# A decoder layer on one core: cross attention in three steps per unit instead of six, with new engine orders

## The diff under test

A unit now passes cross attention in three steps (LAG 2 instead of 5): stage 0 holds the input transposes and the Q, V and K products, stage 1 scores, softmax, outputs and layer norm, stage 2 the gate scores, choice, ranks and scatter. In each engine's step the parts of the three units are put in a new order. The K and V products are parted, as are the copies of Q and K and the waits and copies of the row fill; the counts in waits that guard shared banks and buffers follow the new order. No tile is added and no arithmetic is changed.

```diff
     W = TG * P
-    LAG, START = 5, 8
+    LAG, START = 2, 4
     scale = 1.0 / float(np.sqrt(np.float32(D)))
...
             def body(i, p):
-                if (w := stage(i, 3, UNITS)) is not None:
+                w, z = stage(i, 1, UNITS), stage(i, 2, UNITS)
+                if w is not None:
                     moments_to_line(w, 1 - p)
-                if (w := stage(i, 5, UNITS)) is not None:
-                    scatter(w, 1 - p)
+                if z is not None:
+                    scatter(z, p)
 
...
             def x_transposes(u, p):
...
                 need(pe, x1T_sb, u)
-                need(pe, rank_read, u - 5)
+                need(pe, rank_read, u - 2)
                 for t in range(TG):
...
             def ctx_transposes(u, p):
...
                 need(pe, cT_sb, u)
-                need(pe, x2T_sb, u - 4)
+                need(pe, x2T_sb, u - 1)
                 for t in range(TG):
...
 
-            def kv_products(u, p):
+            def v_products(u, p):
                 pe.wait_ge(cT_sb, u + 1)
-                need(pe, k_sb, u)
-                nc.tensor.matmul(ps_k, consts["xwk"][:], cT[p][:], start=True, stop=True).then_inc(k_mm, 1)
                 need(pe, v_sb, u)
...
 
+            def k_products(u, p):
+                pe.wait_ge(cT_sb, u + 1)
+                need(pe, k_sb, u)
+                nc.tensor.matmul(ps_k, consts["xwk"][:], cT[p][:], start=True, stop=True).then_inc(k_mm, 1)
+
             def scores(w, p):
...
                 need(pe, sub_done, w)
-                need(pe, gate_sb, w - 2)
+                need(pe, gate_sb, w - 1)
                 for t in range(TG):
...
             def x2_transposes(w, p):
                 pe.wait_ge(x2_done, w + 1)
-                pe.wait_ge(cT_sb, upto(w + 5, UNITS))
+                pe.wait_ge(cT_sb, upto(w + 2, UNITS))
                 for t in range(TG):
...
             def gate(w):
...
 
-                pe.wait_ge(sub_done, upto(w + 3, UNITS))
+                pe.wait_ge(sub_done, upto(w + 2, UNITS))
                 need(pe, gate_sb, w)
...
                 pe.wait_ge(both_done, w + 1)
-                pe.wait_ge(x1T_sb, upto(w + 6, UNITS))
+                pe.wait_ge(x1T_sb, upto(w + 3, UNITS))
                 need(pe, rank_read, w)
...
             def body(i, p):
-                if (w := stage(i, 2, UNITS)) is not None:
-                    scores(w, p)
-                if (w := stage(i, 3, UNITS)) is not None:
-                    p_transposes(w, 1 - p)
-                if (u := stage(i, 0, UNITS)) is not None:
+                u, w, z = stage(i, 0, UNITS), stage(i, 1, UNITS), stage(i, 2, UNITS)
+                if z is not None:
+                    x2_transposes(z, p)
+                if w is not None:
+                    scores(w, 1 - p)
+                if u is not None:
                     x_transposes(u, p)
                     ctx_transposes(u, p)
-                if (w := stage(i, 3, UNITS)) is not None:
+                if z is not None:
+                    gate(z)
+                if u is not None:
+                    q_products(u, p)
+                if w is not None:
+                    p_transposes(w, 1 - p)
+                if u is not None:
+                    v_products(u, p)
+                if w is not None:
                     outputs_ready(w)
-                if (u := stage(i, 1, UNITS)) is not None:
-                    q_products(u, 1 - p)
-                if (w := stage(i, 3, UNITS)) is not None:
+                if u is not None:
+                    k_products(u, p)
+                if w is not None:
                     outputs(w, 1 - p)
-                if (w := stage(i, 5, UNITS)) is not None:
-                    ranks(w)
-                if (u := stage(i, 1, UNITS)) is not None:
-                    kv_products(u, 1 - p)
-                if (w := stage(i, 4, UNITS)) is not None:
-                    x2_transposes(w, p)
-                    gate(w)
+                if z is not None:
+                    ranks(z)
 
...
             def copy_cT(u, p):
...
                 need(act, v_mm, u - 1)
+                need(act, k_mm, u - 1)
                 nc.scalar.copy(cT[p][:], ps_ct).then_inc(cT_sb, 1)
 
-            def copy_qk(u, p):
+            def copy_q(u, p):
                 act.wait_ge(q_mm, u + 1)
...
                                      scale=scale).then_inc(q_sb, 1)
+
+            def copy_k(u, p):
                 act.wait_ge(k_mm, u + 1)
+                need(act, s_mm, u - 1)
                 nc.scalar.activation(kT[p][:], ps_k, ACT.Identity, bias=consts["xbk"][:]).then_inc(k_sb, 1)
...
             def exponent(w, p):
...
 
-            def fill_rows(w, p):
+            def rows_ready(w, p):
+
                 act.wait_ge(x2_kept, w + 1)
                 need(act, scattered[p], 64 * (w - p))
+
+            def fill_rows(w, p):
                 for n in range(TOP):
...
             def body(i, p):
-                if (w := stage(i, 3, UNITS)) is not None:
+                u, w, z = stage(i, 0, UNITS), stage(i, 1, UNITS), stage(i, 2, UNITS)
+                if z is not None:
+                    copy_x2T(z)
+                if u is not None:
+                    copy_xT(u, p)
+                if w is not None:
+                    exponent(w, 1 - p)
+                if u is not None:
+                    copy_cT(u, p)
+                    copy_q(u, p)
+                if w is not None:
                     copy_pT(w)
-                if (w := stage(i, 2, UNITS)) is not None:
-                    exponent(w, p)
-                if (u := stage(i, 0, UNITS)) is not None:
-                    copy_xT(u, p)
-                    copy_cT(u, p)
-                if (w := stage(i, 5, UNITS)) is not None:
-                    powers_of_gap(w)
-                if (u := stage(i, 1, UNITS)) is not None:
-                    copy_qk(u, 1 - p)
-                if (w := stage(i, 5, UNITS)) is not None:
-                    fill_rows(w, 1 - p)
-                if (w := stage(i, 4, UNITS)) is not None:
-                    copy_x2T(w)
-                if (w := stage(i, 3, UNITS)) is not None:
+                if z is not None:
+                    powers_of_gap(z)
+                    rows_ready(z, p)
+                if u is not None:
+                    copy_k(u, p)
+                if z is not None:
+                    fill_rows(z, p)
+                if w is not None:
                     layernorm_apply(w, 1 - p)
                     keep_x2(w, 1 - p)
-                if (u := stage(i, -1, UNITS)) is not None:
-                    fetch_x1(u, 1 - p)
+                if (v := stage(i, -1, UNITS)) is not None:
+                    fetch_x1(v, 1 - p)
 
...
             def body(i, p):
-                if (w := stage(i, 5, UNITS)) is not None:
-                    order_scores(w)
-                if (w := stage(i, 2, UNITS)) is not None:
-                    subtract_top(w, p)
-                if (w := stage(i, 5, UNITS)) is not None:
-                    near_scores(w)
-                    count_rows(w)
-                if (w := stage(i, 3, UNITS)) is not None:
+                u, w, z = stage(i, 0, UNITS), stage(i, 1, UNITS), stage(i, 2, UNITS)
+                if w is not None:
+                    subtract_top(w, 1 - p)
+                if z is not None:
+                    copy_gate(z)
+                    order_scores(z)
+                if w is not None:
+                    normalise(w, 1 - p)
+                if z is not None:
+                    near_scores(z)
+                    count_rows(z)
+                if u is not None:
+                    bias_v(u, p)
+                if w is not None:
                     layernorm_stats(w, 1 - p)
                     moments_out(w, 1 - p)
-                if (w := stage(i, 5, UNITS)) is not None:
-                    mixer_weights(w, 1 - p)
-                    row_places(w, 1 - p)
-                if (u := stage(i, 1, UNITS)) is not None:
-                    bias_v(u, 1 - p)
-                if (w := stage(i, 2, UNITS)) is not None:
-                    normalise(w, p)
-                if (w := stage(i, 4, UNITS)) is not None:
-                    copy_gate(w)
+                if z is not None:
+                    mixer_weights(z, p)
+                    row_places(z, p)
 
...
```

## The program it belongs to

```python
def _L0_xattn_ref(query, key, value, Wq, bq, Wk, bk, Wv, bv):
    Q = jnp.einsum('bsd,de->bse', query, Wq) + bq
    K = jnp.einsum('bsd,de->bse', key, Wk) + bk
    V = jnp.einsum('bsd,de->bse', value, Wv) + bv
    scale = 1.0 / jnp.sqrt(jnp.asarray(K.shape[-1], Q.dtype))
    scores = jnp.einsum('bqe,bke->bqk', Q, K) * scale
    attn = jax.nn.softmax(scores, axis=-1)
    return jnp.einsum('bqk,bkv->bqv', attn, V)
...
x = _layernorm(x + _L0_attn_ref(x, ...), axis=-1)
x = _layernorm(x + _L0_xattn_ref(x, ctx_1024, ctx_1024, ...), axis=-1)
x = _layernorm(x + _L0_ffn_ref(x, ...), axis=-1)
```

## The kernel as it stood

| | before |
|---|---|
| time, median of 3 (lowest to highest) | 1186.82 us (1183.76 to 1186.88) |
| the profiled execution, its own time | 1185.02 us |
| its span in the trace | 1183.3 us |
| TensorE busy | 1023.3 us (86%) |
| VectorE busy | 839.9 us (71%) |
| ScalarE busy | 752.5 us (64%) |
| GpSimd busy | 586.5 us (50%) |
| busy from 580 to 600 us, in cross attention: TensorE, VectorE, ScalarE, GpSimd | 15.40, 15.13, 12.25, 15.65 us of 20 |
| mean granted TensorE clock, span; from 580 to 600 us | 0.926; 0.84 |

### Profiler output for the unedited kernel

The page is one execution under the profiler, slowest core; times in us unless marked ns, Lnnn a source line. Parts: engine busy times, 40 slices in busy tenths (PEclk is TensorE's granted clock), DMA queues, the critical chain, the costliest instruction groups (busy, mean ns, idle before and its releaser), DMA issues. The chain is left out here.

```text
span 1183.3 us, 29491 instructions
## 1 busy us (share of the span) xinstructions
PE 1023.3 (86%) x9223; PEld 763.2 (65%) x9223; DVE 839.9 (71%) x2209; ACT 752.5 (64%) x1399; POOL 586.5 (50%) x801
## 2 busy tenths in 40 slices
PE   2799999999999999677777745799999999999965
PEld 1355555555555555445555434799999999999931
DVE  2799999999999999327677765466666566566647
ACT  2688888888888888355666544455555555555526
POOL 2545555555555555104777777244444444444434
PEclk9799999999999999778787757799999999999988
DMA  2000000000000000042232112111111111111157
GB/s 48 10 11 10 10 10 9 9 9 9 9 9 9 9 0 2 1 135 72 89 125 90 46 44 67 45 48 48 46 46 48 45 47 48 43 49 45 37 185 244
DMA packets 70808, 55.11 MB, mean 47 GB/s; under 512 B 11206, under 2 KB 63568, under 8 KB 70752
## 3 DMA queue, kind: packets, MB, share of 16 engines
q1 hardware_dynamic: 50560, 33.13, 10.0%
q0 software_dynamic: 8416, 16.93, 4.3%
q10 hardware_dynamic: 11776, 4.36, 1.4%
HBM read 32.68 MB, written 22.16 MB: 46 GB/s over the span
## 5 line engine op out<-in xcount | busy, mean ns | idle before, releaser
L495 DVE SCALAR_TENSOR_TENSOR near<-ps,c_cw,near 128x512 f32<-128x512 f32 x256 | 177.3, 743 | 21.6 <-ACT near L403 21.6
L1467 DVE TENSOR_TENSOR f_hidden<-ps,f_silu 128x512 f32<-128x512 f32 x135 | 93.4, 692 | 130.4 <-ACT f_silu L1442 113.4
L1374 POOL DMA_INDIRECT results<-f_y,f_place x135 | 134.9, 999 | 33.6 <-POOL f_gate L1372 19.9
L878 POOL DMA_INDIRECT rows<-row,to x128 | 126.1, 985 | 42.8 <-issue 42.8
L271 PE MATMUL ps<-near,qT 128*64 128x512 f32 x512 | 138.3, 619 | 10.4 <-DVE near L503 10.3
L1437 ACT COPY f_w<-w_all 128x512 f32 x135 | 83.6, 619 | 97.1 <-PE ps L1412 96.1
L1398 PE MATMUL ps<-f_xT,f_w 128*128 128x128 f32 x1080 | 143.7, 276 | 0.0
L1403 PE MATMUL ps<-f_xT,f_w 128*128 128x128 f32 x1080 | 143.5, 276 | 0.0
L1412 PE MATMUL ps<-f_w,f_hidden 128*128 128x128 f32 x1080 | 142.7, 275 | 0.0
L177 POOL TENSOR_TENSOR near<-kpad,c_cw 128x1024 f32<-128x1024 f32 x64 | 121.9, 1926 | 28.8 <-ACT kpad L384 28.8
L1398 PEld LDWEIGHTS ps<-f_xT,f_w 128*128 128x128 f32 x1080 | 132.6, 193 | 0.0
(11 more groups left out here) (206 smaller groups left out, 1909.2 us busy)
## 6 DMA issues: line engine op xcount, KB each, us to landing
f_row<-rows SPq DMA_DIRECT2D x135, 65.0 KB, 1.8
c_parts<-results SPq DMA_DIRECT2D x16, 512.0 KB, 5.1
w_natural<-in_L_ffn_w SPq DMA_DIRECT2D x24, 256.0 KB
x_in<-in_x SPq DMA_DIRECT2D x16, 256.0 KB, 2.8
ctx_in<-in_ctx SPq DMA_DIRECT2D x16, 256.0 KB
out<-c_done ACTq DMA_DIRECT2D x16, 256.0 KB, 5.0
results<-f_y,f_place POOLq DMA_INDIRECT x135, 2.3
rows<-row,to POOLq DMA_INDIRECT x128
```

The costliest lines, as they stand in the source:

```text
L495: nc.vector.scalar_tensor_tensor(out=near[half][:, :, j, :], in0=ps_k, scalar=consts["cw"][:, o, 1:2], in1=near[half][:, :, j, :], op0=ALU ...
L878: pool.indirect_dma_start(rows, bass.IndirectOffsetOnAxis(to[p][:, t, n:n + 1], 0), row[p][:, t, n, :], None).then_inc(scattered[p], 16)
L1374: pool.indirect_dma_start(results, bass.IndirectOffsetOnAxis(place[s][:, 0:1], 0), y[s][:], None, bounds_check=last_place, oob_is_err=Fals ...
L1467: nc.vector.tensor_tensor(hidden[p][:], ps_3[p], silu[p][:], ALU.mult).then_inc(hidden_done, 1)
```

## A guess before measuring

GpSimd's scatters (11.9 us per unit) bound the old kernel; a 16.6 us ring would bound the new. Fifteen 16.5 us steps add 248, less about 5, plus 9: last scatter at 792, not 739.6, so 1236 us, range 1217 to 1252.

## Measured

Run time went up by 5.9%.

| | before | after |
|---|---|---|
| time, median | 1185.71 us | 1256.64 us (1254.72 to 1257.42) |
| ratio, 95% interval | | 1.0593 (1.0581 to 1.0606) |
| span in the trace | 1183.3 us | 1255.3 us |
| GpSimd's layer norm power, first to last of 16 | 525.7 to 705.2 us | 521.8 to 785.4 us |
| one step between them (a 15th) | 11.97 us | 17.57 us |

A forecast was written before the change was run, and what follows sets the result against it.

The forecast's parts named there:

- a loss of about 50 us: Whole kernel: the last scatter starts at 792 instead of 739.6 us, giving 1236 us; slower was given 0.93.
- moments, power and apply: Last term of the ring: VectorE's moments, GpSimd's power and ScalarE's apply, 4.0 + 1.65 = 5.7 us.
- the ring: Chain from x2 done through gate, softmax and moments to the next x2: a step can't be shorter, 16.6 us together.
- eight scatters per unit: GpSimd's back-to-back row scatters are the bound before the change, 11.9 us per unit; the other engines only keep pace.
- the other outcome considered: Other units' work fills the waits, GpSimd still sets the step, shorter filling gives about 1175 us; faster had chance 0.05.
- The first scatter comes earlier: Start of GpSimd's row scatters: some 10 us earlier, at about 540 us, as three steps of filling go.
- the tail from the last scatter to the experts: Behind the last scatter: the weight transposes hide less, but the tail stays about as long.
- the stretch from softmax to moments: Ring term: near scores and counts 2.1 us, bias on V about 0.7, wait for outputs about 0.5.
- from x2 to the gate copy: First ring term: TensorE's x2 transposes, scores, two groups of input transposes and gate, about 5.0 us.
- gate copy, ordering and softmax: Second ring term: gate copy and ordering with a softmax part, 2.4 us, with the longer normalise 2.6.
- the last scatter missed its forecast: Last of GpSimd's 128 row scatters: forecast to start at 792 instead of 739.6 us.
- the gate alone: Where the ring closes: the gate of z needs x2 of z, which needs its moments, taken one step before.

## Review

### Why the prediction was right in its direction and too small in size

The forecast was a loss of about 50 us, 1236 us with a range of 1217 to 1252; measured were 1256.64 us, ratio 1.0593 (1.0581 to 1.0606).

**The main cause.** In the new order each step ends on the layer norm's moments, power and apply (5.4 us), and TensorE's next transposes wait for that apply. So the stages no longer overlap from step to step: everything from one apply to the next runs as one chain of 17.3 us, where GpSimd's scatters alone had set 12.0 us. Fifteen steps at 17.57 instead of 11.97 us are 84 us, of which an earlier start and one unit's scatters less behind the last step give back 14. With gate part and apply each one step later, and the orders of TensorE and VectorE kept, the step was 13.69 us and the time 1208.9 us: 48 of the 71 us came back.

**The share of the clock.** TensorE idles 5.5 us in every step, and the granted clock fell with it: 0.69 on average from 560 to 740 us, where the kernel before had 0.77 from 560 to 680. Every x2 transpose behind the idle time took 418 ns or more, at a granted clock of 0.50 in the step looked at, against a median of 273 both in the kernel before and with the gap filled: the lower of the two levels, 1.2 against 2.4 GHz. With 20 useless products put into the gap the clock was 0.93, the step 15.35 us and the time 1224.36 us. So 32 of the 71 us go through the clock; the idle time that the ring makes also slows the ring. As 0.93 is above the 0.77 of the kernel before, a part of the 32 us may be more than the change had cost. This share and that of the cut ring overlap: both together, with 10 added products, gave 1196.38 us, 60 of the 71. The Trainium skill's page "TensorE: Matmul & The Clock Gate", section "HAM oscillation — how this bites in real kernels", tells of a kernel in which a wait in every tile lets the clock fall again for each tile. The trace here agrees, with x2 transposes of 418 ns or more in every step, and with VectorE, GpSimd and ScalarE instead of a DMA as what is waited for.

**What was right.** Before, GpSimd sets the step with eight scatters per unit (11.9 us forecast, 11.97 measured), and the other engines have room. The new order closes a ring longer than that, over x2, gate, softmax, moments, power and apply, and GpSimd then waits (3.5 to 6.5 us in each step from 560 to 740 us), so other units' work did not fill the waits, which was the other outcome considered. The first scatter comes earlier (forecast about 10 us, measured 7.7), and the tail from the last scatter to the experts stays as it was, 8 us in both.

**The step that failed** is one term of the ring's sum, the stretch from softmax to moments. The prediction put VectorE's near scores and counts there, the bias on V and a short wait for the outputs, 2.1 + 0.7 + 0.5 = 3.3 us. In the step read from the trace it took 4.7 us (620.01 to 624.72 us), and TensorE set it: p transposes, V products (1.98 us), K products (1.44 us) and outputs run one after the other, and VectorE, done with its counts, waits 0.51 us for the V products and 1.42 us for the outputs, 1.9 instead of 0.5 us.

What makes the difference is TensorE's clock. In the two of the ten steps from 560 to 740 us in which the V products took 1.09 us, as in every step of the kernel before, the stretch took 3.3 us, just the forecast (3.27 us at a granted clock of 1.00 in the first of them), and the step 15.7 us. In the other eight the V products took 1.98 us and the stretch 4.7 to 5.8; the mean over the ten is 4.6. With the gap filled, a step at the higher clock has 3.27 us again. So the term fits products at the higher clock; that TensorE would idle in each turn of the ring, and its clock fall, is not in the prediction. With near scores and counts moved behind the moments the time did not fall by some 30 us, as it would have if VectorE's work set this stretch, but rose to 1267.87 us; that run also put ScalarE's powers and TensorE's ranks later, so it is the waits in its trace (2.67 and 1.58 us) that speak here, not its time alone.

The other three terms were a little too large: from x2 to the gate copy (5.0 us forecast, 4.7 measured), gate copy, ordering and softmax (2.6 and 2.5), moments, power and apply (5.7 and 5.4). That the first came so close is in part luck, as it was worked out from scores of 1.12 us, which ran at a granted clock of 0.50 in the kernel before, without a word on the clock. The ring summed to 16.6 us, was counted as 16.5 and measured 17.57 on average; 15 times the difference is 16 us, and the first scatter came 3 us later than forecast: together the 18 us by which the last scatter missed its forecast (792 against 809.6 us), within 1.5 us. Beyond that, the 52 us by which the scatters were forecast to end later were put down as a loss of about 50, and the sum behind the experts took 2 us more.

**The cause was also told too narrowly.** The prediction let the ring close through the gate alone: the gate of a unit needs the x2 made one step before. With the gate part alone taken one step later the step stayed at 17.59 us (1268.95 us in all), as ScalarE copies the next unit's x1 only behind the same apply, and TensorE's input transposes then waited 5.6 us for that copy. Only when the apply moved too did the step fall. With TensorE's context transposes and products for the new unit moved behind the outputs, into the idle time, and the copies and the bias with them, the time was 1235.71 us: that order is worth 21 us, not the whole.

**Left open:** the last 11 us between the kernel before and the one with gate part and apply later and 10 added products, about 1 us a step. Its trace still shows a clock of 0.88, 1.6 us of waiting per step by the p transposes for the softmax and 1.9 us by VectorE for the outputs (from 560 to 700 us), but no run took these away. All runs but those of the two kernels and of the two with the apply later were single ones.

### What to carry to other kernels

With fewer stages per unit, add up the longest chain that leads from an instruction in one step to the same instruction in the next, over all engines and their program orders; if it is longer than the busiest engine's work in a step, it becomes the step, however little each engine is busy. Do not let a step end on a long hand-over from engine to engine (here moments, power and apply); put work of another unit behind it, and look for every reader of that hand-over: cutting one of two gave nothing here. Cost TensorE's part of such a chain at the lower clock if the chain leaves it idle in each turn, as here for 5.5 us: the V products took 1.98 instead of 1.09 us in eight steps of ten.

### What the runs showed of the hardware

Work of no use made the kernel faster by 32 us (1256.64 to 1224.36, the latter a single run): 20 products of 128x128 in each step held the granted clock at 0.93 on average instead of 0.69 and shortened the x2 transposes from 421 to 273 ns (medians) and, in seven steps of twelve, the V products from 1.98 to 1.09 us.
